# A GNN kernel's gathered edges, a third of them turned into a dense weight block in DRAM

## The chip, the core and the metric

One Trainium2 chip, one of its cores. The metric is the device time of one execution in microseconds. TensorE's granted clock is one of two levels, 1.2 and 2.4 GHz.

## What is computed

A graph of 12,500 nodes with 64 features and 212,500 edges, sorted by destination (12,500 of them self-loops). Four layer groups, each added to x as a residual, each reading `h = relu(layernorm(x))`:

```python
h = jnp.maximum(_layernorm(x, axis=-1), 0.0)
x = x + _L0_gnn_ref(h, src, dst, edge_weight, ...)   # 3 x (matmul, weighted segment sum, PReLU, batch norm)
h = jnp.maximum(_layernorm(x, axis=-1), 0.0)
x = x + _L1_gnn_ref(h, edge_index, edge_weight, ...) # 3 x (matmul, normalised weighted segment sum, relu)
h = jnp.maximum(_layernorm(x, axis=-1), 0.0)
x = x + _L2_gnn_ref(h, src, dst)                     # one unweighted segment sum
h = jnp.maximum(_layernorm(x, axis=-1), 0.0)
x = x + _L3_gnn_ref(src, dst, h, edge_attr_3, ...)   # attention over each node's edges, with an edge MLP
```

A weighted segment sum is `segment_sum(edge_weight[:, None] * table[src], dst)`. Seven of these, and the attention, each read one row of a node table for every edge. The edge weights of the first six are the same array. The node degrees by source and by destination are needed too.

## The kernel before

The edges, padded to 212,992, lie as 1,664 chunks of 128, one edge to a partition; 16 chunks are a turn, 104 turns a pass. There are eight passes: 0 to 2 (first group, rows of 64), 3 to 5 (second group, rows of 128, 128 and 64), 6 (third group, 64) and 7 (attention). Between the passes lie node stages: TensorE multiplies the nodes, VectorE finishes, SyncE stores the new table to DRAM.

For each chunk of passes 0 to 6:

- GpSimd gathers 128 table rows by an indirect DMA (L504) into one of 16 buffers, with indices that ScalarE copies four chunks at a time (`copy_idx`, L553) once TensorE has summed the chunk that used them before.
- VectorE builds a 128 x 128 one-hot matrix of the local destinations, times the weight (`build_onehot`, L895), in one of 4 buffers.
- TensorE multiplies the gathered rows with it into one of 4 windows of PSUM (`sum_chunk`, L1259).
- VectorE adds the window to the running sum `agg` (`add_window`, L905) at a column read from a register. It builds one-hot k, adds window k - 2, and so on; at a turn's end it adds the last two windows, loads 16 registers (`window_begins`, L908) and begins again.

Work laid beside it: in passes 1 and 2 the histogram of sources and then of destinations (`count`, L1000 and L1001 on VectorE, `count_step`, L1304 on TensorE, 16 a turn); in passes 3 to 6 the edge MLP of the attention, one layer a turn: a product of 512 columns (L1296), a square on ScalarE (L618), a second product of 512 columns (L1299), a root (L622), on VectorE a reciprocal and a product (L957, L959), on ScalarE a Gelu (L628). Each is a step at a fixed place of the engine's program, so what stands behind it on that engine waits.

Pass 7 gathers too, but with long scans on VectorE and about 50 matmuls to 8 chunks (L1345 to L1409).

Of the kernel before, what the change touches and what calls it, by code (L numbers as in the profile page):

```python
# [15 lines left out]
N_NODES = 12500  # L16
# [16 lines left out]
UNIT = HALF // (len(EDGE_PASSES) * TURNS // 2)  # L33
SB = 7
# [8 lines left out]

assert UNIT <= 512 and UNIT * len(EDGE_PASSES) * (TURNS // 2) == HALF

# [27 lines left out]
PASS_AFTER = {0: 0, 1: 1, 2: 2, 4: 3, 5: 4, 6: 5, 8: 6, 10: 7}  # L73
PASS_WIDTH = [64, 64, 64, 128, 128, 64, 64, 128]
# [51 lines left out]
def build(nc, a):  # L126
# [3 lines left out]
    with ctx:  # L130
# [13 lines left out]
        mask_d = dram("mask_d", [2, HALF])  # L144

# [3 lines left out]
        xn = sb("xn", [P, BLOCKS, D])  # L149
        src_i = sb("src_i", [P, CHUNKS + K], I32)  # L150
        dst_i = sb("dst_i", [P, CHUNKS], I32)
# [35 lines left out]
        iota_b = sb("iota_b", [P, P], BF16)  # L187
        end_a = sb("end_a", [P, 1], I32)
# [7 lines left out]
        hist_lo = stage[:, 0, 0:1024].bitcast(BF16).rearrange("p (k w) -> p k w", k=K)  # L196
        hist_hi = stage[:, 1, 0:K * BLOCKS // 2].bitcast(BF16).rearrange("p (k w) -> p k w", k=K)
# [30 lines left out]
        assert at[0] <= NP, at[0]  # L228
        next_i = sflat[:, 0:CHUNKS].bitcast(I32)
# [22 lines left out]
        star = psum[0:D, 7, 0:1]  # L252
        setup_ps = psum[:, 0, 0:8]
# [46 lines left out]
        hist_closed = sem("hist_closed")  # L300
        deg_sum = sem("deg_sum")
# [23 lines left out]
        N_LOADS = 21  # L325
        IN3 = GROUP + 4
        PASS0 = lambda q: q * CHUNKS
        TURN0 = lambda q: q * TURNS
# [18 lines left out]
        def _(sp):  # L347
# [14 lines left out]
            ]  # L362
            for to, of in small_loads:
                sp.dma_start(to, of).then_inc(loaded, 16)
            sp.dma_start(src_i[:], a["src"]).then_inc(rows_loaded, 16)
            sp.dma_start(dst_i[:], a["dst"]).then_inc(rows_loaded, 16)
            sp.dma_start(weight[:], a["ew"]).then_inc(rows_loaded, 16)
            sp.dma_start(base[:], a["base"]).then_inc(rows_loaded, 16)
# [35 lines left out]

            def edge_load(u):
                sp.dma_start(e_in, a["edge_attr"][:, bass.ds(u * UNIT, UNIT)]).then_inc(e_loaded, 16)

# [5 lines left out]
            def edge_pass(f):  # L413


                sp.wait_ge(z_ready, (f + 1) * STEPS)
                start, n = EDGE_TURN0(PASS_AFTER[f]) // 2, TURNS // 2
                edge_load(start)
# [7 lines left out]
            for f in TABLE_STAGES[1:]:  # L426
                store_tables(f)
                if PASS_AFTER[f] in EDGE_PASSES:
                    edge_pass(f)
# [9 lines left out]
            sp.wait_ge(zero_done, len(ZERO_STAGES) * STEPS + 1)  # L439

# [41 lines left out]
        def _(pool):  # L482
# [10 lines left out]
            pool.wait_ge(dve_setup, 2)  # L493
            pool.memset(agg[:, NP:NW], 0.0).then_inc(zero_done, 1)
# [13 lines left out]
            def gather_pass(q):  # L508
# [3 lines left out]
                for t in turns(pool, TURNS):  # L512
                    g = TURN0(q) + t
                    for k in range(K):
# [6 lines left out]
                        gather(q, k)  # L521

            STAGE_OF = {q: f for f, q in PASS_AFTER.items()}
# [23 lines left out]
        def _(act):  # L547
# [3 lines left out]
            def copy_idx(g, turn, h):  # L551

                act.copy(idx[:, 4 * h:4 * h + 4], src_i[:, bass.ds(turn * K + 4 * h, 4)]).then_inc(idx_ready, 1)  # L553
# [54 lines left out]
            act.wait_ge(rows_loaded, 16 * 5)  # L608
            act.wait_ge(dve_setup, 1)
            for h in range(4):  # L610
                copy_idx(0, 0, h)
# [18 lines left out]

            def edge_idx_pass(q):
                for j in turns(act, TURNS // 2, peel=q == EDGE_PASSES[0]):
                    for par in range(2):
                        t = 2 * j + par
                        for h in range(4):
                            if h != 2:
                                edge_step(par, EDGE_TURN0(q) + t, min(h, 2))
                            act.wait_ge(summed, PASS0(q) + t * K + 4 * h + 4)
                            copy_idx(q, t + 1, h)

            def idx_pass(q):
                with act.Fori(0, TURNS) as t:
                    for h in range(4):
                        act.wait_ge(summed, PASS0(q) + t * K + 4 * h + 4)
                        copy_idx(q, t + 1, h)

            def agg_ready(q):
                act.wait_ge(added, PASS0(q + 1))

            for q in range(3):  # L650
                idx_pass(q)
                if q > 0:
                    if q == 1:

                        act.wait_ge(deg_sum, 1)
                        act.activation(deg[:, 0:2, :], deg[:, 0:2, :], ACT.Sqrt).then_inc(deg_sd, 1)
                    if q == 2:
                        act.wait_ge(deg_sum, 2)
                        act.activation(deg[:, 2, :], deg[:, 2, :], ACT.Sqrt).then_inc(deg_sd, 1)
# [11 lines left out]
                act.wait_ge(bn_done, q + 1)  # L671
                node_stage(q + 1)
# [17 lines left out]
            act.wait_ge(zero_done, len(ZERO_STAGES) * STEPS + 1)  # L690
            act.wait_ge(stored[0], 16 * stored_at(12))
# [41 lines left out]
        def _(dve):  # L733
# [3 lines left out]
            def set_up():  # L737
# [26 lines left out]
                dve.tensor_tensor(dst_l[:], dst_i[:], agg[:, 0:CHUNKS].bitcast(I32), ALU.subtract).then_inc(dve_setup, 1)  # L764
# [146 lines left out]

# [66 lines left out]
            for t in turns(dve, TURNS):  # L978
                aggregate(0, t)
# [521 lines left out]
```

## Time and profile before

| | |
|---|---|
| median of 3 runs | 18060.07 us (18059.13 to 18064.27) |
| the profiled execution | 18058.41 us, its span 18056.6 us |
| busy: TensorE, VectorE, ScalarE, GpSimd | 66%, 65%, 19%, 72% of the span |
| DMA | 983 MB, 54 GB/s on average |
| indirect DMAs of GpSimd (L504) | 13,312 |

Busy time leaves out waiting, register and issuing instructions. A matmul of float32 stands in the records as two MATMULs; a transpose as one. Their ends are modelled, so a record of a matmul is longer than the step from one to the next where they follow each other without a gap.

### The profile page before, as it was taken

The page shows a single profiled execution, that of the slowest core. Times are in us where ns is not written, and L with a number is a line of the kernel's source. Part 1 is how long each engine was busy: PE and PEld are TensorE (multiplying, and loading weights), DVE is VectorE, ACT ScalarE, POOL GpSimd, SP SyncE. Part 2 cuts the span into 40 slices and gives each one's busy share as a digit, 9 for nine tenths or more (in the row PEclk, how much of TensorE's full clock was granted, in tenths as well). Part 3 has the DMA queues.
Part 4 walks back from the last instruction along what each step waited for, and adds up shares of the span by engine and source line. Part 5 has one row for each costly group of instructions (what it writes and reads, how often), then busy time and mean ns, then how long its engine had stood idle before and what let it go on. Part 6 is the DMA issues. An engine that isn't in the chain of part 4 may idle for free.

```text
span 18056.6 us, 303739 instructions
## 1 busy us (share of the span) xinstructions
PE 11894.7 (66%) x49252; PEld 6973.3 (39%) x49252; DVE 11677.4 (65%) x36677; ACT 3473.5 (19%) x6607; POOL 12925.1 (72%) x13379
## 2 busy tenths in 40 slices
PE   5555466666666666666666666656555555999998
PEld 3222233333333334444444444222222223777776
DVE  4444466676666676666666665666665555788888
ACT  0000100001000012222222222222233333122222
POOL 5777677776777757777677776777767776577775
PEclk9999999999999996666666665666656666899999
DMA  2111111111111112222222221111111111565554
GB/s 48 26 26 26 24 31 26 26 26 27 26 26 26 26 34 60 59 59 59 66 60 59 59 59 43 33 33 33 33 34 33 33 33 30 141 153 152 153 152 124
DMA packets 951973, 983.42 MB, mean 54 GB/s; under 512 B 562443, under 2 KB 603531, under 8 KB 951916
## 3 DMA queue, kind: packets, MB, share of 16 engines
q0 software_dynamic: 425984, 600.64, 14.9%
q1 hardware_dynamic: 525932, 382.15, 8.1%
q8 instruction: 21, 0.34, 0.0%
q14 instruction: 36, 0.29, 0.0%
HBM read 884.60 MB, written 97.15 MB: 54 GB/s over the span
## 4 chain that ended last, share of the span: by engine, by line
PE 59%; issue 16%; DVE 16%; DVEq 7%; ACT 1%; DMA 0%; SPq 0%; POOL 0%; ACTq 0%; POOLq 0%
PE psum L1259 32%; DVE wide L957 8%; DVEq L908 4%; PE psum L1296 4%; DVE ring L895 4%; PE psum L1345 4%; PE psum L1299 3%; PE psum L1304 3%; PE psum L1371 2%; PE psum L1360 2%; PE psum L1219 1%; PE psum L1409 1%; DVE agg L905 1%; ACT wide L622 1%; PE psum L1406 1%
## 5 line engine op out<-in xcount | busy, mean ns | idle before, releaser
L504 POOL DMA_INDIRECT ring<-table,idx x13312 | 12876.7, 967 | 4629.5 <-issue 3183.8
L1259 PE MATMUL psum<-ring 128*64 128x128 f32 (+1 forms) x23296 | 6994.8, 427 | 5764.8 <-DVE ring L895 3635.7
L1259 PEld LDWEIGHTS psum<-ring 128*64 128x64 f32 (+1 forms) x23296 | 3975.6, 229 | 8706.0 <-issue 5690.2
L905 DVE TENSOR_TENSOR agg<-psum,agg 64x128 f32 (+1 forms) x13312 | 3790.1, 285 | 4869.8 <-PE psum L1259 4505.0
L895 DVE TENSOR_SCALAR ring<-iota,dst_l,weight 128x128 f32<-128x128 f32 x9984 | 3405.5, 351 | 891.6 <-issue 891.3
L553 ACT COPY idx<-src_i 128x4 int32 (+1 forms) x2916 | 562.7, 193 | 9517.2 <-PE psum L1259 9509.6
L957 DVE RECIPROCAL wide<-wide 128x512 f32<-128x512 f32 x416 | 1392.5, 3347 | 8.2
L1304 PE MATMUL psum<-stage 128*128 128x98 bf16 x3328 | 871.9, 262 | 0.0
L1001 DVE TENSOR_SCALAR stage<-iota_b,hist_f 128x98 bf16<-128x98 bf16 x3328 | 856.9, 257 | 0.0
L1296 PE MATMUL psum<-wide,mlp 6*128 6x512 f32 (+1 forms) x832 | 845.8, 1119 | 0.0
L1000 DVE TENSOR_SCALAR stage<-iota_b,hist_f 128x128 bf16<-128x128 bf16 x3328 | 836.6, 251 | 0.0
L1304 PEld LDWEIGHTS psum<-stage 128*128 128x128 bf16 x3328 | 343.1, 103 | 1098.6 <-issue 749.6
L618 ACT ACTIVATE wide<-psum,centred 128x512 f32<-128x512 f32 x416 | 286.0, 687 | 2091.1 <-PE psum L1296 2091.1
L1299 PE MATMUL psum<-wide,blk 128*128 128x512 f32 x832 | 650.0, 875 | 0.0
L895 DVE TENSOR_SCALAR ring<-iota,dst_l 128x128 f32<-128x128 f32 x1664 | 475.4, 294 | 151.0 <-issue 151.0
L628 ACT ACT_TABLE_LOAD x416 | 533.7, 1283 | 7.6
L622 ACT ACT_TABLE_LOAD x415 | 532.4, 1283 | 7.7 <-issue 0.2
L1371 PE MATMUL psum<-wide 128*64 128x128 f32 x3328 | 495.9, 283 | 0.0
L1360 PE MATMUL psum<-ident,ring 128*64 128x128 f32 x3328 | 454.2, 280 | 3.8 <-DMA ring<-table,idx 3.7
L1360 PEld LDWEIGHTS psum<-ident,ring 128*64 128x64 f32 x3328 | 353.1, 137 | 188.3 <-issue 158.4
L1371 PEld LDWEIGHTS psum<-wide 128*64 128x64 f32 x3328 | 346.6, 136 | 84.1 <-issue 34.5
L622 ACT ACTIVATE wide<-psum,small 128x512 f32<-128x512 f32 x416 | 286.0, 687 | 417.6 <-PE psum L1299 417.2
(187 smaller groups left out, 9138.9 us busy)
## 6 DMA issues: line engine op xcount, KB each, us to landing
ring<-table,idx POOLq DMA_INDIRECT x13312, 2.5
wide<-in_dst_rows SPq DMA_DIRECT2D x208, 512.0 KB
edge_d<-wide SPq DMA_DIRECT2D x208, 256.0 KB
wide<-w_table SPq DMA_DIRECT2D x1664, 32.0 KB
wide<-edge_d SPq DMA_DIRECT2D x208, 256.0 KB
wide<-mask_d SPq DMA_DIRECT2D x416, 128.0 KB
table<-stage SPq DMA_DIRECT2D x42, 448.0 KB, 3.0
table<-stage SPq DMA_DIRECT2D x70, 224.0 KB, 2.4
```

The source lines that it names most:

```text
L504: pool.indirect_dma_start(gathered[:, k, 0:PASS_WIDTH[q]], None, table, bass.IndirectOffsetOnAxis(ap=idx[:, k:k + 1], axis=0))\
L622: act.activation(e_sd, e_var, ACT.Sqrt, bias=eps).then_inc(e_act, 1)
L895: dve.tensor_scalar(onehot[:, k % 4, :], iota[:], dst_l[:, bass.ds(col, 1)], scale, ALU.is_equal, ALU.mult).then_inc(onehot_ready, 1)
L905: dve.tensor_tensor(to, (window3[k % 2] if q == 7 else window[k % 4])[0:w], to, ALU.add).then_inc(added, 1)
L957: own.step(dve.reciprocal(e_sd, e_sd))
L1001: dve.tensor_scalar(hist_hi[:, k, :], iota_b[:, 0:BLOCKS], hist_f[:, 1, k:k + 1], None, ALU.is_equal).then_inc(hist_ready, 1)
L1259: pe.matmul(window[k % 4][0:w], gathered[:, k, 0:w], onehot[:, k % 4, :], start=True, stop=True)\
L1296: pe.matmul(e_prod, w, x, start=True, stop=True).then_inc(e_mm, 1)
L1299: pe.matmul(e_var, blk[:], e_sq, start=True, stop=True).then_inc(e_mm, 1)
L1304: pe.matmul(hist, hist_lo[:, k, :], hist_hi[:, k, :], start=False, stop=False).then_inc(hist_used, 1)
L1360: pe.matmul(to, gathered[:, h * GROUP + k, 0:64], ident[:], start=False, stop=False, skip_group_check=True)
L1371: last = pe.matmul(to, w1_win[:, h * GROUP + k, :], spread[:, 4 * s + j, :], start=False, stop=k == GROUP - 1, skip_group_check=True)
```

## The change

In passes 1 to 5 only 1,120 of the 1,664 chunks are gathered (70 turns of 104). The other 544 chunks (34 turns), one of three fixed stretches of the sorted edges, have destinations within 4,167 neighbouring nodes; for these a dense block of weights, sources by destinations, is built in DRAM and multiplied on TensorE with the whole table, two blocks of 512 destinations at a time (4 pairs, and a rest of 71 columns).

- **Set-up.** VectorE turns the edge arrays so that the chosen stretch comes last (two strided copies and one at a dynamic offset for each of five arrays). SyncE writes 231 MB of zeros to `a_d` during the first 70 turns of pass 0.
- **Pass 0** still gathers all 1,664 chunks. Beside its last 34 turns GpSimd issues one scattered, accumulating DMA of 128 single floats for each of the 544 chunks, each waiting for the one before to have landed (`a_done`), one after each gather. The edges of a chunk that share a cell are summed first: TensorE transposes the keys (`turn_keys`), VectorE compares (`compare`), TensorE sums (`sum_same`), VectorE chooses the address (`place`), one turn ahead; GpSimd waits for `put_ready` at each such turn's start. The histogram of the sources moves from pass 1 to pass 0, that of the destinations is spread over passes 1 and 2 (12 of 16 chunks of each turn), and its ring shrinks from 16 buffers to 4.
- **Passes 1 to 5.** For each pair 98 blocks of 256 sources x 512 destinations (512 KB each) are streamed by SyncE through 7 buffers, with 49 pieces of the table. Over 256 gathered chunks TensorE interleaves 98 calls of `multiply_block`, two matmuls of 512 columns each; VectorE adds the result once for each pair. `agg` also gets the 1,120 windows.
- **Edge MLP.** Passes 3 to 5 have 26 layers for every 16 turns in place of 16; ScalarE issues the MLP's DMAs, which SyncE did. Passes 6 and 7 are as before.
- **Buffers.** The ring of blocks lies over `xn`, so x is saved to DRAM before pass 3 and loaded again after passes 2 and 5. The index arrays are loaded again before pass 7.

The diff's core:

```diff
+POOL_TURNS = 70
+DENSE_TURNS = TURNS - POOL_TURNS
+SPAN = (N_NODES + len(WINDOWS)) // len(WINDOWS)
+PAIRS = SPAN // (2 * COLS)
+JOBS = BLOCKS // 2
+SLOTS = 7
+PAIR_TURNS = 16
+HIST_RING = 4
+COUNTED = 12
+PAIR_LAYERS = 26
+LAYER_AT = [n * PAIR_TURNS * K // PAIR_LAYERS + 1 for n in range(PAIR_LAYERS)]
...
+            for x in range(FILLS):
+                sp.dma_start(a_d[x * JOBS * ENTRY:(x + 1) * JOBS * ENTRY].rearrange("(p r c) -> p r c", p=P, r=16),
+                             zeros.unsqueeze(1).to_broadcast([P, 16, JOBS * ENTRY // P // 16])).then_inc(filled, 16)
...
+                def load(i, e, both):
+                    m = JOB0(q) + i * 2 * JOBS + e
+                    x, job = (e % 2, e // 2) if both else (0, e)
+                    cols = COLS if both else REST
+                    if not (isinstance(m, int) and m < SLOTS):
+                        sp.wait_ge(dense_used, m - SLOTS + 1)
+                    if x == 0:
+                        sp.dma_start(t_ring(job % SLOTS, w), rows[job]).then_inc(t_in[job % SLOTS], 16)
+                    sp.dma_start(a_ring[:, e % SLOTS, :, 0:cols],
+                                 blocks[bass.ds((2 * i + x) * JOBS + job, 1), :, :, 0:cols]
+                                 .rearrange("o p j c -> (o p) j c")).then_inc(a_in[e % SLOTS], 16)
...
                         gather(q, k)
+                        if u is not None:
+                            if not (isinstance(u, int) and u == 0 and k == 0):
+                                pool.wait_ge(a_done, 16 * (u * K + k))
+                                settle(pool)
+                            pool.indirect_dma_start(cells, bass.IndirectOffsetOnAxis(ap=sc_idx[x][:, k:k + 1], axis=0),
+                                                    sc_val[x][:, k:k + 1], None, compute_op=ALU.add)\
+                                .then_inc(a_done, 16)
...
+            def compare(u, x, k):
+                n = u * K + k
+                dve.wait_ge(key_turned, n + 1)
+                if not (isinstance(n, int) and n < 2):
+                    dve.wait_ge(same_summed, n - 1)
+                key = key_now[x][:, k:k + 1]
+                dve.tensor_scalar(same[k % 2], key_rows[k % 2], key, None, ALU.is_equal)
+                dve.scalar_tensor_tensor(same_before[k % 2], key_rows[k % 2], key, later, ALU.is_equal, ALU.mult)\
+                    .then_inc(same_ready, 1)
...
+                for j in range(2):
+                    last = pe.matmul(dense[x][0:w, 0:cols], t_ring(job % SLOTS, w)[:, j, :],
+                                     a_ring[:, e % SLOTS, j, 0:cols], start=job == 0 and j == 0,
+                                     stop=job == JOBS - 1 and j == 1)
+                last.then_inc(dense_used, 1)
...
+                def stretch(i, n_turns, jobs, both):
+                    done = 0
+                    for n in range(n_turns * K):
+                        sum_chunk(q, i * PAIR_TURNS + n // K, n % K)
+                        beside(i, n, both)
+                        due = min(jobs, max(0, (n - 1) * jobs // (n_turns * K - 6)))
+                        for e in range(done, due):
+                            multiply_block(q, i, e, both)
+                        done = due
...
+            def first_turn(t, u=None, x=None):
+                for k in range(K):
+                    sum_chunk(0, t, k)
+                    count_step(t * K, k)
+                    if u is not None:
+                        turn_keys(u, x, k)
+                        if k:
+                            sum_same(u, k - 1)
+                if u is not None:
+                    sum_same(u, K - 1)
```

## Rows read from the trace of the kernel before

**Rows 1.** Page, part 1: busy us, share of span, instructions by engine.

```profile
PE 11894.7 (66%) x49252; PEld 6973.3 (39%) x49252; DVE 11677.4 (65%) x36677; ACT 3473.5 (19%) x6607; POOL 12925.1 (72%) x13379
```

**Rows 2.** Windows inside each pass: us, busy by engine (count), PEclk, DMA share, GB/s.

```profile
300.00:2200.00 1900.00, 956.95 (x3032) 458.87 (x3030) 826.22 (x3030) 73.22 (x379) 1438.42 (x1516) 1.00 0.14 26
2400.00:4200.00 1800.00, 1205.36 (x4294) 560.60 (x4295) 1252.87 (x5995) 69.15 (x358) 1363.71 (x1433) 1.00 0.14 26
...
6800.00:8700.00 1900.00, 1156.15 (x3423) 769.73 (x3423) 1203.89 (x3232) 524.06 (x857) 1436.59 (x1522) 0.62 0.22 59
8900.00:10800.00 1900.00, 1159.86 (x3420) 772.50 (x3420) 1202.18 (x3231) 523.12 (x855) 1436.80 (x1521) 0.62 0.22 59
11200.00:13000.00 1800.00, 1075.24 (x3234) 512.26 (x3234) 1107.72 (x3059) 496.19 (x808) 1361.95 (x1437) 0.62 0.16 33
...
15600.00:17800.00 2200.00, 2200.00 (x16079) 1609.12 (x16075) 1891.68 (x3655) 492.62 (x1098) 1602.81 (x1461) 1.00 0.59 152
```

**Rows 3.** Timeline of GpSimd in pass 1: start, us, instruction, idle before.

```profile
3005.31 0.94 POOL L504 DMA_INDIRECT ring<-table,idx  x1 [0.30 <-issue]
3006.56 0.95 POOL L504 DMA_INDIRECT ring<-table,idx  x1 [0.30 <-ACT idx L553]
```

**Rows 4.** Groups by line and shape, whole run: busy us, mean ns, idle, releasers.

```profile
L504 POOL DMA_INDIRECT ring<-table,idx x13312 | 12876.7, 967 | 4629.5 <-issue 3183.8 <-ACT idx L553 520.7 <-DMA table<-stage 396.1
...
L1259 PE MATMUL psum<-ring 128*128 128x128 f32 x6656 | 1943.0, 434 | 1632.1 <-DVE ring L895 1260.3 <-issue 355.7 <-DMA ring<-table,idx 11.1
...
L957 DVE RECIPROCAL wide<-wide 128x512 f32<-128x512 f32 x416 | 1392.5, 3347 | 8.2
...
L1001 DVE TENSOR_SCALAR stage<-iota_b,hist_f 128x98 bf16<-128x98 bf16 x3328 | 856.9, 257 | 0.0
...
L764 DVE TENSOR_TENSOR dst_l<-dst_i,agg 128x1664 f32<-128x1664 int32 x1 | 1.9, 1891 | 0.0
```

**Rows 5.** The same grouping, TensorE, 300 to 2200 us (pass 0).

```profile
L1259 PE MATMUL psum<-ring 128*64 128x128 f32 x3032 | 957.5, 432 | 943.6 <-issue 557.6 <-DVE ring L895 385.5
```

**Rows 6.** Timeline of TensorE in pass 7.

```profile
16000.44 1.02 PE L1354 MATMUL psum<-wide,ident 128*128 128x512 f32 x2
16001.39 1.09 PE L1360 MATMUL psum<-ident,ring 128*64 128x128 f32 x8
...
16003.84 0.49 PE L1345 MATMUL psum<-wide,stage 128*128 128x128 f32 x2
16004.17 0.60 PE L1397 MATMUL psum<-ident,wide 128*128 128x128 f32 x4
```

**Rows 7.** Timeline of TensorE in pass 3.

```profile
8004.13 1.91 PE L1296 MATMUL psum<-wide,mlp 128*128 128x512 f32 x2
8005.84 0.42 PE L1259 MATMUL psum<-ring 128*128 128x128 f32 x1
```

**Rows 8.** Timeline around a turn's end in pass 1.

```profile
3006.10 0.28 DVE L905 TENSOR_TENSOR agg<-psum,agg 64x128 f32 x1 [0.90 <-PE psum L1259]
...
3008.52 0.35 DVE L895 TENSOR_SCALAR ring<-iota,dst_l,weight 128x128 f32<-128x128 f32 x1 [1.45 <-issue]
...
3009.11 0.47 PE L1259 MATMUL psum<-ring 128*64 128x128 f32 x1 [2.94 <-DVE ring L895]
```

**Rows 9.** Timeline around an edge layer's normalisation in pass 3.

```profile
8009.87 3.35 DVE L957 RECIPROCAL wide<-wide 128x512 f32<-128x512 f32 x1
...
8013.93 0.34 DVE L895 TENSOR_SCALAR ring<-iota,dst_l,weight 128x128 f32<-128x128 f32 x1
...
8014.32 1.12 PE L1259 MATMUL psum<-ring 128*128 128x128 f32 x3 [2.43 <-DVE ring L895]
```

**Rows 10.** Page, part 6: issues, KB each, us to landing.

```profile
ring<-table,idx POOLq DMA_INDIRECT x13312, 2.5
...
table<-stage SPq DMA_DIRECT2D x70, 224.0 KB, 2.4
```

**Rows 11.** Source view of L504: time from issue to landing.

```profile
DMA to landing us min/median/max: 2.3/2.5/6.8
```

More of the change, by code:

```diff
@@ L252, in build @@
         star = psum[0:D, 7, 0:1]
+        dense = [psum[:, 2 + x, :] for x in range(2)]
+        key_rows = [psum[:, 2 + x, 0:P] for x in range(2)]
+        totals, befores = psum[:, 1, 0:K], psum[:, 1, K:2 * K]
         setup_ps = psum[:, 0, 0:8]
@@ new lines, in set_up @@
+                link(dve.tensor_tensor(raw_l, raw_dst, raw_base, ALU.subtract))
+                for to, raw in ((src_i[:, 0:CHUNKS], raw_src[:, 0:CHUNKS]), (dst_i, raw_dst), (weight[:], raw_w),
+                                (dst_l[:], raw_l), (base[:], raw_base[0:1])):
+                    rows = to.shape[0]
+                    both = (twice.bitcast(I32) if to.dtype == I32 else twice)[0:rows]
+                    for s in range(2):
+                        own.step(dve.tensor_copy(
+                            both.rearrange("p (r c) -> p r c", r=2)[:, :, s * (CHUNKS // 2):(s + 1) * (CHUNKS // 2)],
+                            raw.rearrange("p (j s) -> p s j", s=2)[:, s].unsqueeze(1)
+                            .to_broadcast([rows, 2, CHUNKS // 2])))
+                    own.wait()
+                    link(dve.tensor_copy(to, both[:, bass.ds(begin, CHUNKS)]))
@@ L910, in window_begins, with at_column, add_dense, dense_pass @@
                     skip_runtime_bounds_check_because="destinations are nodes")[1]
+            def at_column():
+                return nc.values_load_multi_w_load_instructions(
+                    sel[0:1, 7:8], engines=[mybir.EngineType.DVE], min_val=0, max_val=LAST_COLUMN,
+                    skip_runtime_bounds_check_because="at most the last column")[1][0]
+            def add_dense(q, i, both):
+                w, at, cols = PASS_WIDTH[q], at_column(), COLS if both else REST
+                dve.wait_ge(added, PASS0(q) + (i * PAIR_TURNS + (PAIR_TURNS if both else REST_TURNS)) * K)
+                dve.wait_ge(dense_used, JOB0(q) + (2 * i + (2 if both else 1)) * JOBS)
+                for x in range(2 if both else 1):
+                    to = agg[0:w, bass.ds(at + (2 * i + x) * COLS, cols)]
+                    dve.tensor_tensor(to, dense[x][0:w, 0:cols], to, ALU.add).then_inc(dense_added, 1)
+            def dense_pass(q, each, turn):
+                for i in own.turns(PAIRS, each, peel=0):
+                    dve.wait_ge(dense_added, TILE0(q) + 2 * i)
+                    settle(dve)
+                    for r in range(PAIR_TURNS):
+                        turn(i, r)
+                    add_dense(q, i, True)
+                dve.wait_ge(dense_added, TILE0(q) + 2 * PAIRS)
+                for t in range(PAIRS * PAIR_TURNS, POOL_TURNS):
+                    turn(None, t)
+                add_dense(q, PAIRS, False)
             def aggregate(q, t, beside=None):
@@ new lines, in first_turn, with step @@
+            def first_turn(t, u=None, x=None):
+                if u is not None:
+                    dve.tensor_copy(key_now[x], keys[:, bass.ds(u * K, K)]).then_inc(keys_made, 1)
+                    dve.wait_ge(keys_made, u + 1)
+                count = counts(src_i, t * K, t * K, K)
+                def step(k):
+                    count(k)
+                    if u is not None:
+                        compare(u, x, k)
+                aggregate(0, t, {k: (lambda k=k: step(k)) for k in range(K)})
+                if u is not None:
+                    place(u, x)
@@ L1312, in _ @@
                 if q == 2:
+                    pe.wait_ge(hist_kept, 1)
+                else:
                     pe.wait_ge(deg_sum, 1)
```

482 lines of the change are left out of this document (384 added, 98 removed).

## The prediction, made before the changed kernel ran

> **What bounds the kernel now.** I read the page's busy times first [rows 1]: no engine is above 72%, so the average names no bound. The windows come next, one inside each pass [rows 2]. The reader is to see that passes 0 to 6 gather at one pace whatever lies beside them: 1,516 gathers in 1,900 us in pass 0 and 1,522 in pass 3, that is 1.25 us each, though TensorE and VectorE do far more in the second. The timeline of GpSimd says what that pace is [rows 3]: 0.95 us of instruction and 0.30 us of issue, next to next. The groups add that most of its idle time is "issue", not another engine [rows 4]. So seven passes cost 1,664 x 1.25 = 2,080 us each, 14,560 of the 18,058.4 us of the profiled execution (span 18,056.6; the median is 18,060.1, so the two can be used as one). Pass 7 has TensorE busy all through [rows 2] and isn't touched.
>
> **Relief.** Passes 1 to 5 lose 544 gathers each: 5 x 544 x 1.25 = -3,400 us, if GpSimd stays what ends last. The floor of such a pass is 1,120 x 1.25 = 1,400 us, 20 us a turn.
>
> **What TensorE gets in these passes.** A pair brings 98 blocks of two 512-column matmuls over 16 turns, 6.1 blocks a turn. The price depends on the clock. In pass 7 a 512-column matmul to the next instruction takes 16001.39 - 16000.44 = 0.95 us with the wait between [rows 6]; in pass 3 the same shape takes 1.71 [rows 7]. The granted clock is 1.00 (2.4 GHz) in the one and 0.62 on average, a mix of both levels, in the other [rows 2]. The column PEclk reads 1.00 in pass 0 as well, but a 128-column record lasts 432 ns there [rows 5], as in pass 3 (434, [rows 4]), against 0.27 to 0.28 in pass 7 (8 records begin 0.11 apart within 1.09 us, [rows 6]); I read pass 0 as 1.2 GHz in fact. Where TensorE is fed without a gap it has 2.4. In passes 1 to 5 it would be fed nearly so, and I take 2.4 with short falls. The Trainium skill, TensorE: Matmul & The Clock Gate, Part 1, says that the slow level is the default and that sustained activity releases it; the trace agrees (0.62 against 1.00), and by that rule the block matmuls bring the fast level themselves.
>
> Per turn at 2.4 GHz: 16 sums x 0.33 (one wait, two records, 16003.84 to 16004.17, [rows 6]) = 5.3; 6.1 x (0.86 + 0.95) = 11.1, the first of the two without a wait. That is 16.4, under 20. In passes 1 and 2 come 12 counts at some 0.15 (98 columns of bf16 in one record, an estimate from half of a sum) = 1.8. Then the stall at a turn's end: VectorE adds window 15, loads registers and builds one-hot 0, and TensorE idles 2.94 us [rows 8]; the blocks behind chunk 15 cover 0.7 of it. 16.4 + 1.8 + 2.2 = 20.4 us, 64 turns and six at 20: 1,426 us, 26 over the floor, +52 for both passes. VectorE has 16 x 0.49 (a one-hot and an add back to back) + 12 x 0.33 + 2.5, under 15 us. The table's pieces and blocks are 126 to 160 GB/s and the gathers 26 to 59; pass 7 moves 152 GB/s at 0.59 of the engines [rows 2], so the stream fits.
>
> Passes 3 to 5 carry 1.63 layers a turn: 3.25 matmuls x 0.95 = 3.1, so 19.5 of work. Stalls: 1.6 at the turn's end (no histogram to prepare). And each layer holds VectorE from 8009.87 to the next one-hot at 8013.93; TensorE idles 2.43 us even at today's pace [rows 9]. When both are behind, VectorE enters the reciprocal 0.5 us after sum k-2 and TensorE gets its next one-hot 4.9 us after it; it has two sums and 1.2 blocks for that, 2.8 us, and idles 2.1. Times 1.63: 3.4. For spells at 1.2 GHz after such gaps I add 1. Together 25.5 us a turn: 64 x 25.5 + 120 = 1,750 us, +350 over the floor, +1,050 for three passes. Bounds: the floor itself (0), and 1.2 GHz throughout, below.
>
> **Pass 0.** It keeps its 1,664 gathers and gets 544 scatters, each begun only when the one before has landed. The trace shows no accumulating DMA, so its period P (one gather and one scatter) is bounded. From below: two indirect DMAs of GpSimd are 2.5 us [rows 3], one gather's landing (2.5 median, [rows 10]) plus 0.3 of issue is 2.8. From above: a read of 2.5 and then a write to DRAM of 2.4 [rows 10], with 0.3, is 5.2; the longest landing of a gather is 6.8 [rows 11]. The read and the write of one float should overlap in part, and I take 3.8, nearer the lower end because nothing else is large in the DMA engines then. 544 x (3.8 - 1.25) = +1,387. At each of the 34 turns GpSimd waits for `place`, which needs the last chunk of the turn before landed, summed, added and compared: some 6.5 us, of which the last scatter covers 3.5; 34 x 3 = +102. The compare chain itself (sum 0.6, count, transpose, two compares of 0.3, one-hot 0.35) is about 2.7 us and hides under P; if P were 2.5, this chain would be the bound, so 2.8 stays the lower end. Together +1,489.
>
> The Trainium skill, DMA: Bandwidth & Descriptors, "Anatomy of one DMA", gives about 2.0 us fixed for a DMA of GpSimd, mostly the receipt of the write. Estimated by it a period is 0.95 + 0.30 + 2.0 = 3.25 us and the sum 300 us lower; the trace's 2.5 from issue to landing of a gather agrees with its order.
>
> **Small terms.** Fifteen copies of 1,664 elements, at the 1.9 us of L764 [rows 4], and some small ones, +35. The zeros, 231 MB in the 1,400 us ahead of turn 70, are 165 GB/s, near pass 7's rate at 0.59 busy: hidden; at half that rate turn 70 would begin 1,400 us late, which I give 1 in 50. Starts, joins of pairs, saving and reloading x: +65. Node stages that begin with TensorE at the fast level: -50. Sum +50.
>
> **Sum.** -3,400 + 52 + 1,050 + 1,489 + 50 = -759; 18,058 - 759 = 17,299, told as 17,300 us.
>
> **Rivals.**
> A, slower: the chained scatters. All else as above, the break-even is P = 3.8 + 759/544 = 5.2 us. At 6 us the time is 17,299 + 544 x 2.2 = 18,500. For it: every scatter waits for the last, and it reads and writes DRAM. Against: 128 floats are little, and a gather's whole way is 2.5. Chance 0.18.
> B, slower by far: TensorE stays at 1.2 GHz. A turn of passes 3 to 5 is then 16 x 0.53 + 6.1 x 3.5 + 3.25 x 1.81 + 1 = 36.8 us, 2,475 a pass, and of passes 1 and 2 33.8, 2,283; the kernel takes about 21,200. For it: 0.62 in today's edge passes, and idle gaps that stay. Against: TensorE would be busy over 0.9 of the time, as in pass 7. Chance 0.04.
> C, faster: TensorE stays hidden, passes 1 to 5 run at the floor of 1,400. 17,299 - 1,102 = 16,200. For it: 19.5 us of work fits in 20, and 16 buffers of gathers smooth the stalls. Against: the stalls of [rows 8, 9] are more than the half microsecond left. Chance 0.15. If P is 2.8 as well, 15,700.
> D, the change does its work but the edge passes end at 2,000, because the MLP's chain of three engines comes round each 9.8 chunks and not 16: 17,299 + 750 = 18,050, no change. Chance 0.05.
> The forecast's own case holds 0.58, and 16,800 to 17,900 is its own range.
>
> **Numbers.** Predicted 17,300 us. The range 16,200 to 18,500 reaches to C and to A at P = 6. A measurement of this kernel can tell about 0.2% (36 us) from no change. Faster: the own case, C and a small part of A and D, 0.77. Slower: most of A, B, half of D, 0.21. Within 0.2%: 0.02.
>
> **What the profile after would show.** 10,592 gathers (2,720 fewer) and 544 scatters; in the last third of pass 0 pairs of them 3.8 us apart, with idle time of GpSimd ended by a landing; in passes 1 and 2 gathers 1.27 us apart; in passes 3 to 5 1.55 apart, GpSimd waiting for ScalarE's index copies and those for TensorE; TensorE above 85% busy with a clock of about 0.95; 512-column records near 0.6 us. The prediction is wrong where P is outside 2.8 to 5, where the clock in the dense passes is under 0.85, or where the block matmuls wait for their DMA.

## The result, and the profile after

Forecast 17,300 us, measured 17,787.8 us (median of 4, 17,785.0 to 17,798.7) against 18,060.3 (median of 4): the ratio is 0.985, interval 0.9833 to 0.9867. The change makes the kernel 272 us faster where the forecast had 759. The profiled execution took 17,785.8 us, its span 17,783.8.

The page of the changed kernel, part 1, answers to [rows 1]: TensorE's busy time grew by 983 us, GpSimd's fell by 1,530.

```profile
PE 12877.7 (72%) x54826; PEld 7133.5 (40%) x54826; DVE 10567.0 (59%) x32727; ACT 3337.9 (19%) x5926; POOL 11395.4 (64%) x11204
```

The windows of the changed kernel, columns as in [rows 2]: the gathers alone in pass 0, its dense turns, passes 1, 2, 3, 6 and 7.

```profile
400.00:1400.00 1000.00, 667.23 (x2399) 312.98 (x2399) 691.68 (x3343) 38.45 (x199) 758.96 (x792) 1.00 0.44 159
1700.00:3600.00 1900.00, 637.41 (x3272) 446.81 (x3271) 690.43 (x3042) 22.60 (x117) 1196.78 (x935) 1.00 0.16 9
4000.00:5300.00 1300.00, 1140.02 (x3988) 470.21 (x3986) 731.27 (x3431) 44.86 (x232) 882.12 (x929) 0.91 0.61 177
5600.00:6600.00 1000.00, 874.85 (x3084) 362.09 (x3084) 566.71 (x2658) 34.81 (x180) 686.35 (x723) 0.91 0.61 180
7300.00:9000.00 1700.00, 1321.37 (x4107) 707.82 (x4106) 962.48 (x2290) 522.93 (x760) 972.99 (x1030) 0.88 0.59 182
...
13000.00:14900.00 1900.00, 1133.36 (x3414) 544.55 (x3414) 1128.01 (x3222) 584.42 (x901) 1437.44 (x1519) 0.61 0.17 33
15400.00:17600.00 2200.00, 2200.00 (x16076) 1609.25 (x16076) 1895.11 (x3655) 492.44 (x1098) 1750.99 (x1462) 1.00 0.61 152
```

The reader is to see four things. In pass 0 ahead of the scatters a gather still takes 1000 / 792 = 1.26 us; the zeros are written in the first part of this window and before it, and a window wholly beside them (the last section) has 400 / 319 = 1.25. In the dense turns 935 instructions, 467 pairs, take 1,900 us: 4.06 a pair, forecast 3.8 and 3 us a turn, which is 3.99. In passes 1 and 2 a gather takes 1.40 and 1.38 (forecast 1.27), in pass 3 1.65 (1.55). And the granted clock is 0.91 and 0.88, not 0.95: TensorE falls back to 1.2 GHz again and again. TensorE is 88% busy in passes 1 and 2, but 78% in pass 3, where over 85% was forecast. Passes 6 and 7 are unchanged.

The length of each pass, from the start of its first gather to that of its last:

| us | pass 0 | 1 | 2 | 3 | 4 | 5 |
|---|---|---|---|---|---|---|
| before | 2,086 | 2,091 | 2,091 | 2,078 | 2,078 | 2,083 |
| forecast | 3,569 | 1,426 | 1,426 | 1,750 | 1,750 | 1,750 |
| after | 3,643 | 1,542 | 1,532 | 1,825 | 1,819 | 1,827 |

All that lies between the passes grew by some 46 us (forecast 50). The groups by line of the changed kernel, as [rows 4] (lines moved: L504 is L648, L1259 is L1628, L957 is L1227; L1644 are the block matmuls, L673 the scatters):

```profile
L648 POOL DMA_INDIRECT ring<-table,idx x10592 | 10485.7, 990 | 5330.7 <-issue 3093.2 <-ACT idx L719 1287.9 <-PE psum L1628 786.4
L1644 PE MATMUL psum<-xn_flat,stage 128*64 128x512 f32 (+3 forms) x8820 | 4412.8, 630 | 6.9 <-DMA xn_flat<-a_d 6.9
L1628 PE MATMUL psum<-ring 128*64 128x128 f32 (+1 forms) x17856 | 4324.8, 355 | 4431.5 <-DVE ring L1141 2631.5 <-issue 1552.4 <-DMA ring<-table,idx 219.5
...
L1227 DVE RECIPROCAL wide<-wide 128x512 f32<-128x512 f32 x416 | 1391.3, 3344 | 45.4 <-ACT wide L795 41.2 <-issue 1.7
L673 POOL DMA_INDIRECT a_d<-wide x544 | 857.7, 1577 | 541.7 <-DMA a_d<-wide 510.1 <-issue 31.7
```

The block matmuls waited 6.9 us in all for their DMA, so the stream is not the cause. The rows to look at are the gathers' waits for ScalarE and TensorE and, behind them, TensorE's for VectorE's one-hots.

Timeline of GpSimd in the dense turns of pass 0 (start, us, instruction, idle before), and under it the source view of the scatter:

```profile
2499.18 1.57 POOL L673 DMA_INDIRECT a_d<-wide  x1 [1.06 <-DMA a_d<-wide]
2501.06 0.99 POOL L648 DMA_INDIRECT ring<-table,idx  x1 [0.30 <-issue]
2503.10 1.58 POOL L673 DMA_INDIRECT a_d<-wide  x1 [1.05 <-DMA a_d<-wide]
```

```profile
L673 POOL DMA_INDIRECT a_d<-wide x544: 1569/1577/1632, 1581.6 to 3790.8; - x182
...
DMA to landing us min/median/max: 2.9/3.1/4.3
```

The chain is as forecast, one landing after another, 3.92 us from scatter to scatter. The gather's 0.99 us hides inside the landing.

Timeline of TensorE around two turns' ends in pass 1 (L1707 are the histogram's matmuls, which stand only beside the first 12 chunks of a turn; so the sum in front of the first of them is a turn's first):

```profile
5798.12 0.38 PE L1628 MATMUL psum<-ring 128*64 128x128 f32 x2
5801.35 0.68 PE L1628 MATMUL psum<-ring 128*64 128x128 f32 x2 [2.85 <-DVE ring L1141]
...
5802.97 3.68 PE L1644 MATMUL psum<-xn_flat,stage 128*64 128x512 f32 x4
...
5807.89 1.93 PE L1644 MATMUL psum<-xn_flat,stage 128*64 128x512 f32 x4
...
5824.57 0.63 PE L1628 MATMUL psum<-ring 128*64 128x128 f32 x2 [2.91 <-DVE ring L1141]
5825.13 0.26 PE L1707 MATMUL psum<-hist_hi,stage 128*128 128x98 bf16 x1
5825.32 3.28 PE L1644 MATMUL psum<-xn_flat,stage 128*64 128x512 f32 x4
```

This is the find of the study. The turn's end leaves TensorE empty for 2.9 us, as in [rows 8]: the cover that I counted on isn't there at most turns' ends. Of the 60 within the pairs of pass 1, 36 have a gap of 3.0 us on average and 24, with a block behind the last chunk, one of 1.7; the three joins of pairs have 7.3. And a block (two matmuls, four records) that takes 1.93 us later in the turn takes 3.68 and 3.28 behind the gap: the clock has fallen. I call a stretch at 1.2 GHz a spell.

From the clock's and TensorE's records each pass can be split in three: the gaps (TensorE without a record for over 0.6 us), what the spells cost (half of the time at 1.2 GHz outside the gaps), and the rest, which is TensorE's work at 2.4 GHz with its small waits. The split is an estimate: no run takes the spells away and leaves the gaps. Means for one pass, in us:

| | gaps | spells | rest | pass |
|---|---|---|---|---|
| passes 1, 2: forecast | 141 | 0 | 1,285 | 1,426 |
| passes 1, 2: after | 188 | 164 | 1,185 | 1,537 |
| passes 3 to 5: forecast | 320 | 64 | 1,368 | 1,752 |
| passes 3 to 5: after | 385 | 201 | 1,238 | 1,824 |

The last six turns of each pass have no pair beside them, only the rest of 71 columns. They run at the gathers' floor (120 and 121 us), although 44 us (passes 1 and 2) and 38 us (3 to 5) of the spells' cost lie there: those cost the pass nothing. The forecast has these turns wholly in its rest. The 64 turns of the pairs alone, in us a turn:

| | gaps | spells | rest | turn |
|---|---|---|---|---|
| passes 1, 2: forecast | 2.2 | 0 | 18.2 | 20.4 |
| passes 1, 2: after | 2.7 | 1.9 | 17.6 | 22.1 |
| passes 3 to 5: forecast | 5.0 | 1.0 | 19.5 | 25.5 |
| passes 3 to 5: after | 5.7 | 2.5 | 18.4 | 26.6 |

### The profile page after: what moved, and what is told of

Same layout as the page of the kernel before. It is cut to its first block, busy times and chain, and to the rows that moved or that the text cites. A ratio compares the mean times of both kernels' runs of the same rounds, so it can differ in the third digit from the quotient of the medians.

```text
span 17783.8 us, 289327 instructions
## 1 busy us (share of the span) xinstructions
PE 12877.7 (72%) x54826; PEld 7133.5 (40%) x54826; DVE 10567.0 (59%) x32727; ACT 3337.9 (19%) x5926; POOL 11395.4 (64%) x11204
## 4 chain that ended last, share of the span: by engine, by line
PE 60%; DVE 18%; issue 12%; DVEq 5%; DMA 3%; ACT 2%; POOL 0%; SPq 0%; POOLq 0%; ACTq 0%
PE psum L1644 19%; PE psum L1628 16%; DVE wide L1227 8%; PE psum L1799 4%; DVE ring L1141 3%; DVEq L1154 3%; PE psum L1700 3%; PE psum L1707 3%; PE psum L1825 3%; PE psum L1703 2%; PE psum L1814 2%; DVE agg L1151 2%; DMA a_d<-wide 1%; PE psum L1588 1%; PE psum L1863 1%
## 5 line engine op out<-in xcount | busy, mean ns | idle before, releaser
L648 POOL DMA_INDIRECT ring<-table,idx x10592 | 10485.7, 990 | 5330.7 <-issue 3093.2
L1628 PE MATMUL psum<-ring 128*64 128x128 f32 (+1 forms) x17856 | 4324.8, 355 | 4431.5 <-DVE ring L1141 2631.5
L1151 DVE TENSOR_TENSOR agg<-psum,agg 64x128 f32 (+1 forms) x10592 | 3004.8, 284 | 4503.1 <-PE psum L1628 4072.1
L1628 PEld LDWEIGHTS psum<-ring 128*64 128x64 f32 (+1 forms) x17856 | 2601.5, 186 | 6932.1 <-issue 4952.1
L1644 PE MATMUL psum<-xn_flat,stage 128*64 128x512 f32 (+3 forms) x8820 | 4412.8, 630 | 6.9 <-DMA xn_flat<-a_d 6.9
L1141 DVE TENSOR_SCALAR ring<-iota,dst_l,weight 128x128 f32<-128x128 f32 x7264 | 2513.2, 352 | 722.0 <-issue 720.0
L1644 PEld LDWEIGHTS psum<-xn_flat,stage 128*64 128x64 f32 (+1 forms) x8820 | 1418.0, 183 | 1495.2 <-issue 1453.1
L1227 DVE RECIPROCAL wide<-wide 128x512 f32<-128x512 f32 x416 | 1391.3, 3344 | 45.4 <-ACT wide L795 41.2
L673 POOL DMA_INDIRECT a_d<-wide x544 | 857.7, 1577 | 541.7 <-DMA a_d<-wide 510.1
L1275 DVE TENSOR_SCALAR hist_hi<-iota_b,hist_f 128x98 bf16<-128x98 bf16 x3344 | 847.0, 253 | 0.3
L1707 PE MATMUL psum<-hist_hi,stage 128*128 128x98 bf16 x3344 | 816.1, 244 | 1.4 <-DVE hist_hi L1275 0.5
L1707 PEld LDWEIGHTS psum<-hist_hi,stage 128*128 128x128 bf16 x3344 | 334.9, 100 | 890.6 <-issue 611.4
```

The costliest lines, as they stand in the source:

```text
L648: pool.indirect_dma_start(gathered[:, k, 0:PASS_WIDTH[q]], None, table, bass.IndirectOffsetOnAxis(ap=idx[:, k:k + 1], axis=0))\
L673: pool.indirect_dma_start(cells, bass.IndirectOffsetOnAxis(ap=sc_idx[x][:, k:k + 1], axis=0), sc_val[x][:, k:k + 1], None, compute_op=ALU. ...
L1141: dve.tensor_scalar(onehot[:, k % 4, :], iota[:], dst_l[:, bass.ds(col, 1)], scale, ALU.is_equal, ALU.mult).then_inc(onehot_ready, 1)
L1151: dve.tensor_tensor(to, (window3[k % 2] if q == 7 else window[k % 4])[0:w], to, ALU.add).then_inc(added, 1)
L1227: own.step(dve.reciprocal(e_sd, e_sd))
L1275: dve.tensor_scalar(hist_hi[:, k % HIST_RING, :], iota_b[:, 0:BLOCKS], hist_f[:, 1, k:k + 1], None, ALU.is_equal).then_inc(hist_ready, 1)
```

## The experiments

A time with a range is the median of four runs, and its ratio is to the kernel before, with the 95% interval; the others are single runs, where four runs of one kernel here differ by up to 21 us. The lengths of passes are read from the traces. All start from the changed kernel.

**Two blocks behind each turn's last chunk.** The order of the 98 blocks of a pair is changed, nothing else:

```diff
+                        for n in range(K - 1, last - K, K):
+                            put[n] = 2
...
-                        due = min(jobs, max(0, (n - 1) * jobs // (n_turns * K - 6)))
+                        due = sum(put[:n + 1])
```

> The same blocks in another order: in passes 1 to 5 two of the 98 calls of multiply_block stand behind the last chunk of each of 15 turns of a pair, the other 68 spread evenly. Theory 1 (the miss of 487 us is the drain of TensorE at each turn's end, 2.9 us, and the spell at 1.2 GHz that follows it, a clock share of 0.23 at half in pass 1): passes 1 and 2 fall from 1,542 and 1,531 us to about 1,430 each with a mean clock near 1.0, passes 3 to 5 lose 60 to 100 us each, the kernel about 17,350. Rival 1 (the price of a block or of a sum with its waits is what I mis-sized): passes stay within 20 us, 17,790. Rival 2 (VectorE's own turn, 14 us of work and 3 us of preparation, is late): TensorE's idle time moves to the middle of the turn, 17,750.

17,356.3 us (17,353.5 to 17,361.2), ratio 0.961, 0.960 to 0.963: 432 us gained by order alone. Passes 1 and 2 take 1,409 us, the floor; passes 3 to 5 lose 53 us each, a little under the 60 to 100 expected. The window of pass 1, and a turn's end there with its last chunks (L1644 are the blocks, the sum at 4717.61 is the next turn's first):

```profile
4000.00:5200.00 1200.00, 1082.62 (x4094) 460.97 (x4092) 748.87 (x3515) 46.23 (x239) 909.64 (x953) 0.96 0.64 191
```

```profile
4711.03 0.40 PE L1628 MATMUL psum<-ring 128*64 128x128 f32 x2 [0.82 <-DVE ring L1141]
4711.27 1.88 PE L1644 MATMUL psum<-xn_flat,stage 128*64 128x512 f32 x4
4712.99 1.35 PE L1628 MATMUL psum<-ring 128*64 128x128 f32 x6
4714.18 3.60 PE L1644 MATMUL psum<-xn_flat,stage 128*64 128x512 f32 x8
4717.61 0.38 PE L1628 MATMUL psum<-ring 128*64 128x128 f32 x2
```

The two blocks (4714.18) fill the turn's end: where the gap was 2.9 us there is none, here and at each of the 60 turns' ends within the pairs of pass 1; the joins keep theirs. The gap of 0.82 us in the first line lies inside the turn, ahead of chunk 12, and the block behind it runs at the fast level. Gaps fell from 188 to 101 us a pass, spells from 164 to 75 (49 of these in the last six turns), with the clock's share at 0.96. In passes 3 to 5, where the layers' stalls stay, gaps only fell from 385 to 351 and spells from 201 to 197. Where the gap goes, the spell goes.

**The next turn's one-hots ahead of the last adds.** The same stall taken from the other side: VectorE builds one-hots 0 and 1 of the next turn before it adds windows 14 and 15 and loads the registers.

```diff
+                    elif held:
+                        add_window(q, n - 2, K - 2 + k, held[k])
...
+                    if k == 1 and held:
+                        begin = window_begins(t * K, K)
+                if hold:
+                    return begin[K - 2:K]
```

> In passes 1 to 5 VectorE builds one-hots 0 and 1 of the next turn before it adds the last two windows and loads the 16 registers, within the 16 turns of a pair. Theory 1: TensorE has two chunks to work on during the 1.45 us of register loads, the idle time of a turn's end falls from 2.9 to about 1 us and the clock stays up; passes 1 and 2 near 1,440, passes 3 to 5 lose 60 to 100 each, the kernel about 17,400. Rival 1 (prices of sums and blocks): no change, 17,790. Rival 2 (VectorE late in general): little change, since it has the same work.

17,180.6 us (17,172.8 to 17,187.6), ratio 0.952, 0.950 to 0.953. Passes 1 and 2 reach the same 1,408 us by a wholly different edit, which leaves the stall at the turn's end as the cause. Passes 3 to 5 fell to 1,711, some 113 us each, more than I gave them: gaps 385 to 322, spells 201 to 154.

**Blocks behind the edge layers too.** As the first, and two blocks at the chunk at which VectorE enters the reciprocal.

```diff
+                        if q in EDGE_PASSES:
+                            for at in LAYER_AT:
+                                if at + 5 < last - 5 and not put[at + 5]:
+                                    put[at + 5] = 2
```

> As the order with two blocks behind each turn's last chunk, and in passes 3 to 5 two more blocks behind the fifth chunk after each edge layer's first product, where TensorE waits for the one-hot behind VectorE's reciprocal. Theory 1: passes 1 and 2 as in the first order, passes 3 to 5 from 1,825 to 1,500-1,600 us each, as 19.5 us of work a turn and little idle time leave; the kernel about 16,800. Rival 1: 17,790. Rival 3 (the MLP's chain over three engines has a pace of its own): passes 3 to 5 stay over 1,700.

16,781.2 us (16,772.6 to 16,793.6), ratio 0.929, 0.928 to 0.931. As expected; passes 3 to 5 are 1,584.

**Both together.** The last two edits in one kernel.

> Both the order that fills both stalls and VectorE's carry over the turn's end. Theory 1: no more than 50 us below the order alone, since the two remove the same idle time at a turn's end: 16,750. If VectorE's place in the turn matters by itself, 150 us or more below it.

16,740.7 us (16,738.0 to 16,750.4), ratio 0.927, 0.926 to 0.929. Passes 3 to 5: 1,567.

**What pass 0 pays.** Three kernels. In the first GpSimd gives the semaphore's increment itself and no scatter is issued (the weight blocks stay zero); in the second the scatters stay but the keys' transposes, comparisons and sums are left out (edges aren't merged, and the low seven bits of each address are the partition's number, so that no two of a scatter share a cell); in the third the scatter writes without adding.

```diff
-                            pool.indirect_dma_start(cells, bass.IndirectOffsetOnAxis(ap=sc_idx[x][:, k:k + 1], axis=0),
-                                                    sc_val[x][:, k:k + 1], None, compute_op=ALU.add)\
-                                .then_inc(a_done, 16)
+                            pool.sem_inc(a_done, 16)
```

> Leaves out the 544 accumulating DMAs (the block stays zero, so the output lacks those edges); the keys' transposes, compares and sums stay, and so does the wait for the addresses at each turn's start. As predicted (the scatter's chain sets P = 3.8, the compare chain alone would give 2.7): dense turns of pass 0 at 2.7 to 2.9 us a chunk, the kernel 600 to 700 us faster, 17,150. Rival (the compare chain is the bound and the scatter hides under it): the same time. Rival (the compare chain hides even under gathers of 1.25): 1,500 us faster.

```diff
-                    if u is not None:
-                        compare(u, x, k)
...
-                dve.wait_ge(same_summed, u * K + K)
...
-                        turn_keys(u, x, k)
```

> Keeps the 544 accumulating DMAs, one after another, and leaves out the transposes, compares and sums; addresses are made distinct within a DMA by the partition number, and each edge's own weight is added (other cells, so another output). As predicted: the period of 3.9 to 4.0 us stays, only the wait at each turn's start shrinks by some 2 us: the kernel 50 to 90 us faster, 17,720. Rival (the compare chain is the bound): 500 us or more faster.

```diff
-                                                    sc_val[x][:, k:k + 1], None, compute_op=ALU.add)\
+                                                    sc_val[x][:, k:k + 1], None)\
```

> The scattered DMA writes and does not accumulate (where two chunks meet in a cell the later one stays, another output). Theory (the accumulate's read of DRAM is what makes the scatter 3.1 us from issue to landing, where a gather takes 2.5, and its instruction 1.58 us, where a gather's takes 0.95): 2.3 to 2.6 us to landing, 0.95 us of instruction, P about 3.3, the kernel 350 us faster, 17,430. Rival (it is the direction, a write to DRAM, that costs): no change.

Measured 16,907.5, 17,713.5 and 17,361.1 us. The source views of L673, the first of the kernel without scatters (where it is the increment), the second of the one that doesn't add:

```profile
L673 POOLq EVENT_SEMAPHORE  x544: 17/17/17, 1580.9 to 2914.9; - x182
```

```profile
L673 POOL DMA_INDIRECT a_d<-wide x544: 974/975/1040, 1581.2 to 3360.3; - x182
...
DMA to landing us min/median/max: 2.1/2.1/4.2
```

First to last of the 544: 2,209 us in the changed kernel, 1,779 without the addition, 1,334 without scatters, that is 4.07, 3.28 and 2.46 us each. Within a turn one scatter follows the last in 3.90 us (median) in the changed kernel and 2.98 without the addition; the rest is the wait for the addresses at each turn's start. So the scatters cost 880 us of the whole, and 427 of them are the addition: the instruction takes 1.577 us where the plain one takes 0.975, and lands 1.0 us later. The comparisons are hidden: 74 us came back without them, as expected. Without scatters their chain is the bound, at 2.46 us a chunk (forecast 2.7): GpSimd issues the 16 gathers of a turn at 1.25 us and then idles 18 to 22 us at each of the 34 turns' starts for the addresses. I had expected 240 us more for that kernel: the chain is shorter than I took it to be.

**One column.** All block matmuls but each pair's first have one column and one half of the sources (the dense weights are not applied); the blocks are still streamed.

```diff
+                n_cols = cols if job == 0 else 1
+                last = pe.matmul(dense[x][0:w, 0:n_cols], t_ring(job % SLOTS, w)[:, 0, :],
+                                 a_ring[:, e % SLOTS, 0, 0:n_cols], start=job == 0, stop=job == JOBS - 1)
```

> All DMAs of the blocks stay, but 96 of the 98 blocks of a pair are one matmul of one column instead of two of 512 (another output). Theory 1 (TensorE sets the end of passes 1 to 5): all five fall to GpSimd's floor of 1,400 us, 1.25 us a gather, though the stream still moves; the clock falls to its low level; the kernel about 17,783 - 142 - 131 - 3 x 425 = 16,240. Rival (the stream slows the gathers or its landings are waited for): passes stay above 1,450.

16,893.3 us, 650 above what I expected, and the miss is worth more than a hit. Its windows in passes 1 and 3:

```profile
4000.00:5200.00 1200.00, 812.04 (x3358) 449.03 (x3359) 770.79 (x3529) 46.01 (x238) 910.32 (x951) 0.51 0.65 191
7300.00:8300.00 1000.00, 625.53 (x2140) 445.06 (x2141) 641.15 (x1499) 356.33 (x512) 639.17 (x676) 0.64 0.66 207
```

Passes 1 and 2 are at the floor (1.26 us a gather) although the clock is 0.51. Passes 3 to 5 stop at 1,594 to 1,623 us: TensorE without its load runs mostly at 1.2 GHz, and the layers' stalls, with no blocks to cover them, stay. Two kernels asked whether it is the stalls.

**No reciprocal.** The reciprocal of 512 columns in each edge layer is a copy of 2 columns (the layers aren't normalised), in the changed kernel and in the one-column kernel.

```diff
-                    own.step(dve.reciprocal(e_sd, e_sd))
+                    own.step(dve.tensor_copy(e_sd[:, 0:2], e_sd[:, 0:2]))
```

> The changed kernel with the 512-column reciprocal of each edge layer (L1227, 3.35 us) replaced by a copy of two columns, so the edge layers aren't normalised; all else stays. It prices the layer stall of the forecast alone. Forecast's theory: a layer stall of 2.1 us x 1.63 a turn (3.4) goes nearly whole, and the clock spells that follow it too; passes 3 to 5 fall from 1,825 us to 1,570 to 1,600 each (as passes 1 and 2 at 1,535, with 1.3 us a turn more work of TensorE), the whole by about 16 us more for pass 7's or pass 6's layers at the most: 17,080 us. Rival, the chain of the edge layers over TensorE, ScalarE and VectorE sets the pace of these passes: it would lose 3.35 us of about 11 to 13 us per layer, and the passes fall further, to about 1,450.

> The one-column kernel (all block matmuls after the first of a pair have one column, so the dense weights are not applied) with the same reciprocal left out. It asks why the one-column kernel kept passes 3 to 5 at 1,595 to 1,623 us where 1,400 was expected. Theory: TensorE, little loaded, runs there at 1.2 GHz, and the layer stalls of 3.7 us and the turn's end of 2.9 us leave it some 14 us of work at that clock plus 9 us of stalls in a turn of 20; without the reciprocal the stalls are about 4 us, and the passes reach the gathers' floor, 1,405 to 1,420 us; the whole 16,300 us. Rival, something else paces them (the ScalarE index copies queued behind the layers, or the streams of blocks): they stay above 1,550, the whole above 16,700.

16,629.8 and 16,285.4 us. Windows in pass 3, the first kernel and then the second:

```profile
7200.00:8400.00 1200.00, 1070.26 (x3664) 577.53 (x3664) 583.70 (x2017) 482.50 (x691) 865.77 (x916) 0.94 0.76 239
```

```profile
7200.00:8400.00 1200.00, 894.56 (x3035) 625.21 (x3034) 599.74 (x2086) 460.52 (x676) 897.16 (x946) 0.62 0.73 229
```

The second answers the question: passes 3 to 5 are at 1,403 us, 1.25 a gather, with the clock still at 0.62. The stalls of VectorE's 3.35 us instruction held them, not the copies of the indices or the stream. The first shows that I had under-priced the layer stall: passes 3 to 5 fell from 1,824 to 1,440, 384 us or 6.0 a turn, where my two terms for it (3.4 and 1.0) make 4.4. Gaps went from 385 to 127 us and spells from 201 to 96, which is 363 of the 384. The rival had said 1,450 and its number came in, but not its mechanism: it needs TensorE to wait for the layers, and the waits say otherwise. TensorE's largest waits in the changed kernel, 7300 to 9000 us, pass 3 (us in total, times, longest):

```profile
PE psum L1628 <- DVE ring L1141: 360.3, 145, 6.8
PE psum L1703 <- ACT wide L791: 6.3, 19, 0.3
```

**The reciprocal in three parts.** 176, 168 and 168 columns, one part a chunk; the same work. Once alone, once on top of the kernel with both cures.

```diff
+                def norm_part(g, part):
+                    if part == 0:
+                        dve.wait_ge(e_act, 3 * g + 2)
+                    cols = slice((0, 176, 344)[part], (176, 344, 512)[part])
+                    own.step(dve.reciprocal(e_sd[:, cols], e_sd[:, cols]))
...
+                            steps[(at + 5 + part) % K] = step
```

> The changed kernel with one edit: each layer's reciprocal of 512 columns is done in three parts (176, 168, 168 columns) in three steps one chunk apart, so that one-hots and window sums go between them; the work is the same. If what costs passes 3 to 5 is that TensorE runs out of one-hots while the 3.35 us instruction holds VectorE (and that the clock falls after it), the parts of 1.15 us hide behind the two one-hots that are ahead and the passes come near those of the kernel without the reciprocal, 1,440 us: I expect 1,480 each, the whole 16,780 us. Rival, VectorE's time is what counts: the same 3.35 us a layer stay in its path and the passes stay at 1,825, the whole 17,790.

> The same split on top of the kernel with carried one-hots and two blocks behind each turn's end and each layer (16,740.7 us). Passes 1 and 2 stay at the floor, 1,408; passes 3 to 5 fall from 1,567 on average to 1,430: 16,740 - 3 x 137 = 16,330 us. Rival as above: 16,740, no change.

Alone 17,305.0 us (17,304.3 to 17,319.9), ratio 0.959, 0.957 to 0.960; on top 16,622.5 (16,617.4 to 16,624.2), ratio 0.920, 0.919 to 0.922. Both missed their size. The direction is the stall's, and the rival's "no change" is out, but alone it brought 155 us a pass, not 345, and on top 39 us a pass, not 137. Whether VectorE's time counts in part, as the rival has it in full, these runs don't show. VectorE in pass 3 of the first, and TensorE beside it, show what is left:

```profile
7701.34 1.19 DVE L1235 RECIPROCAL wide<-wide 128x168 f32<-128x168 f32 x1
7702.57 0.75 DVE L1239 SCALAR_TENSOR_TENSOR wide<-psum,centred,wide 128x512 f32<-128x512 f32 x1
7703.23 0.34 DVE L1141 TENSOR_SCALAR ring<-iota,dst_l,weight 128x128 f32<-128x128 f32 x1
```

```profile
7703.63 0.49 PE L1646 MATMUL psum<-ring 128*128 128x128 f32 x2 [1.79 <-DVE ring L1141]
7703.95 1.88 PE L1662 MATMUL psum<-xn_flat,stage 128*128 128x512 f32 x4
```

The last part and the product behind it still hold VectorE 1.9 us in one piece, and TensorE idles 1.79 us. The best kernel of the study is the last, 8.0% under the kernel before and, by the medians, 6.6% under the changed one. Its passes 3 to 5 take 1,528 us: gaps 149, spells 121. That is still 120 us more than its passes 1 and 2 take, and what holds these is open; I haven't tried more parts.

## Why the prediction was right or wrong

The direction, the range (16,200 to 18,500) and the mechanisms (which engine waits for which, and where) held; the size did not. The forecast fell short by 488 us: pass 0 +68, passes 1 and 2 +222, passes 3 to 5 +221, the small terms -3, and -20 because the five passes before were 10,420 us and not 10,400.

- **Relief, 5 x 544 x 1.25.** Right: the floor of 1,400 us a pass was measured, 1,403 to 1,415, wherever TensorE was out of the way.
- **The step that failed: TensorE's turn, 20.4 us in passes 1 and 2 and 25.5 in passes 3 to 5, by its terms for the 1.2 GHz spells.** I wrote "I take 2.4 with short falls" and priced the falls at 0 and at 1 us a turn; by the split above they cost 1.9 and 2.5. Over the 64 turns of five passes that is 537 us. The gaps before them, 2.2 and 5.0 us a turn by forecast, measured 2.7 and 5.7, another 190: at a turn's end I counted 0.7 us of cover, and 36 of 60 ends have none, and a join of pairs idles 7.3 us. The work itself was over-priced, 18.2 and 19.5 us a turn for 17.6 and 18.4 (a block takes 1.72 us to the next instruction where I had 1.81, and three sums in a row 0.66 where I had 0.33 each), which gave back 292. Net 435: 22.1 and 26.6 us a turn. The spells alone were mis-sized by more than the whole shortfall of the forecast, and it is luck that the over-priced work hid part of it: with the work priced right the forecast would have been short by 780.
- **The clock.** By the Trainium skill, TensorE: Matmul & The Clock Gate, Part 1, a kernel whose TensorE pauses often between bursts can swing between the two levels, and pays for each return. The trace agrees: 61 separate spells in pass 1, 0.91 granted. I had used only the other half of that page, that steady work releases the fast level. In the changed kernel the fall follows most gaps but not each: in the pairs of passes 1 and 2 a spell stands at or just behind 106 of the 124 gaps of over 1.5 us, in passes 3 to 5 behind 258 of 362. Behind the gap of 0.82 us above, the block took 1.88, and so did one behind a gap of 2.62 in pass 3 of the changed kernel:

```profile
7724.18 0.94 PE L1628 MATMUL psum<-ring 128*128 128x128 f32 x4 [2.62 <-DVE ring L1141]
7724.96 1.88 PE L1644 MATMUL psum<-xn_flat,stage 128*128 128x512 f32 x4
```

- **Pass 0.** Right within 68 us of 1,489. The dense turns took 2,209 us for 2,169: from scatter to scatter within a turn it is 3.91 us on average for 3.8, and over a turn's start 6.5, which is 2.6 more for 3. Another 28 lie ahead of them. Rival A, P over 5.2, is out.
- By the Trainium skill, DMA: Bandwidth & Descriptors, "Anatomy of one DMA", a fixed 2.0 us a DMA made P an estimated 3.25 us. In the traces the scatter that doesn't add has a period of 2.98 within a turn, near that and below it; the accumulating one has 3.90, 0.65 above.
- **The zeros** are hidden, as forecast, though at another rate (below). **Small terms** right, 46 for 50. **Its own signs of being wrong** were P outside 2.8 to 5, a clock under 0.85 and blocks that wait for their DMA. None came (3.9; 0.91 and 0.88; 6.9 us in all): they were too wide to catch a miss of this size.
- **Rivals.** B out: 0.91 and 0.88 of the clock where the blocks run. C out for the change as it stands, and reached in passes 1 and 2 with a better order. D out: TensorE waited 6.3 us for ScalarE's part of the layers in 1,700.

## What to carry to other kernels

When idle time of TensorE is to be filled with work, price each gap that stays twice: once as itself, once as the slow matmuls behind it; here 2.7 us of gaps a turn cost another 1.9, and 5.7 another 2.5, by the estimate above. So spend filler where the engine would otherwise stop, not evenly: the same 98 blocks in another order were worth 432 us, more than the whole change had brought. And when removing an engine's load doesn't reach the expected floor, look at the stalls that its work had covered, and at its clock: in the one-column kernel it fell from 0.88 to 0.64 in pass 3, and taking the stall away reached the floor at 0.62. How much of that miss was the clock's no run shows.

## What the runs showed of the hardware

- An accumulating scatter of 128 single floats holds GpSimd for 1.577 us and lands in 3.1 (median); the same without the addition 0.975 and 2.1.
- Broadcast zeros go to DRAM at 411 GB/s with the DMA engines full, and gathers beside them keep their pace (319 in 400 us): the window of the changed kernel, columns as above. I had taken 165 GB/s over 1,400 us.

```profile
200.00:600.00 400.00, 264.21 (x960) 125.15 (x959) 273.55 (x1337) 15.46 (x80) 303.10 (x319) 1.00 1.01 411
```

- In the changed kernel the PEclk column shows 1.00 in pass 0, and yet the 128-column records of the sums there last 441 ns (400 to 1400 us), as at 1.2 GHz; the clock's own records begin only after it, at 3,893 us. A column that never moves should be held against the length of a known record, as in [rows 5].
- A reciprocal of 128 x 512 float32 takes 3.35 us on VectorE, 168 columns 1.19, while a product of the same 512 columns takes 0.75.
